# Moving the rotation's last parts and stores into the second attention block, and reordering VectorE's work in loading and the first chunk

**Trace summary.** How to read it: one execution, slowest core, us unless ns; L and a number is a source line. 1 busy time by engine, 2 the same in 40 slices (tenths; PEclk the granted TensorE clock), 3 DMA queues, 4 the chain that set the end, 5 groups by cost and what they waited for, 6 DMA issues and landing times. The chain is left out here.

```text
span 2138.6 us, 43645 instructions
## 1 busy us (share of the span) xinstructions
PE 2003.8 (94%) x16326; PEld 1248.5 (58%) x16326; DVE 1640.1 (77%) x2925; ACT 1345.5 (63%) x2591; POOL 511.8 (24%) x572
## 2 busy tenths in 40 slices
PE   4998989999999999998998999968999999999999
PEld 3887733333333333346887888853444444448898
DVE  6776699999999999927775544869999999927333
ACT  4444348888888888872444455643777777753544
POOL 2000142111141241241101211675321212122110
PEclk9999979999999999999999999986999999999999
DMA  4002953244345345122001000495556565420000
GB/s 149 1 0 103 322 75 53 46 72 87 68 82 97 69 71 94 46 56 89 0 0 65 1 0 1 132 292 81 92 99 116 102 118 97 88 60 26 25 20 30
DMA packets 124373, 161.62 MB, mean 76 GB/s; under 512 B 54668, under 2 KB 77900, under 8 KB 124180
## 3 DMA queue, kind: packets, MB, share of 16 engines
q1 hardware_dynamic: 106820, 119.14, 26.4%
q0 software_dynamic: 16256, 37.82, 6.6%
q10 hardware_dynamic: 1104, 2.10, 0.3%
HBM read 94.02 MB, written 63.70 MB: 74 GB/s over the span
## 5 line engine op out<-in xcount | busy, mean ns | idle before, releaser
L1604 ACT ACTIVATE att_probs<-att_s_exp 128x512 f32<-128x512 f32 (+3 forms) x1792 | 883.3, 551 | 203.3 <-PE att_s_exp L1504 172.1
L1637 DVE TENSOR_REDUCE maxes<-att_s_max 128x2 f32<-128x1024 f32 x640 | 771.6, 1222 | 32.3 <-PE att_s_max L1462 26.6
L1529 PE MATMUL att_o_ps<-att_probs,att_v_st 128*32 128x256 f32 (+2 forms) x6400 | 513.6, 393 | 10.1 <-ACT att_o_sb L1583 8.9
L1529 PEld LDWEIGHTS att_o_ps<-att_probs,att_v_st 128*32 128x32 f32 x6400 | 127.1, 108 | 254.4 <-issue 136.8
L1631 DVE CUSTOM_DVE_ANT_0 att_s_max<-att_s_max,mask_q 128x384 f32<-128x384 f32 (+3 forms) x512 | 235.4, 523 | 23.3 <-PE att_s_max L1462 20.9
L1504 PE MATMUL att_s_exp<-first_q,first_k 64*128 64x512 f32 (+3 forms) x672 | 177.7, 470 | 1.2 <-DMA first_q<-att_m_parts 0.6
L1462 PE MATMUL att_s_max<-first_k,first_q 62*128 62x512 f32 (+3 forms) x672 | 145.7, 432 | 35.3 <-DVE neg_max L1616 18.9
L1504 PE MATMUL att_s_exp<-w_lo,w_hi 64*128 64x512 f32 x640 | 164.6, 498 | 1.0 <-DMA w_lo<-att_m_parts 1.0
L1712 POOL TENSOR_TENSOR att_m_parts<-m_turned,att_zeros 32x128 fp32r<-32x128 f32 x64 | 29.0, 454 | 497.1 <-ACT m_turned L1572 360.4
L1504 PEld LDWEIGHTS att_s_exp<-w_lo,w_hi 64*128 64x128 f32 x640 | 63.1, 183 | 133.6 <-ACT att_probs L1604 123.6
L1504 PEld LDWEIGHTS att_s_exp<-first_q,first_k 64*128 64x128 f32 x672 | 78.5, 188 | 100.8 <-ACT att_probs L1604 88.6
(11 more groups left out here) (327 smaller groups left out, 4389.8 us busy)
## 6 DMA issues: line engine op xcount, KB each, us to landing
attention_rows<-att_o_sb POOLq DMA_DIRECT2D x64, 256.0 KB, 4.5
output_wide<-attention_weights POOLq DMA_DIRECT2D x36, 256.0 KB, 5.4
first_q<-q_parts SPq DMA_DIRECT2D x132, 64.0 KB, 5.3
first_k<-k_parts SPq DMA_DIRECT2D x66, 128.0 KB, 4.6
q_parts<-qkv_parts SPq DMA_DIRECT2D x16, 512.0 KB, 4.6
k_parts<-qkv_parts SPq DMA_DIRECT2D x16, 512.0 KB, 4.1
v_rows<-qkv_vt SPq DMA_DIRECT2D x16, 512.0 KB, 4.4
att_v_raw<-v_rows SPq DMA_DIRECT2D x32, 256.0 KB, 6.2
```

Source lines behind the costliest of these rows:

```text
L1529: mm = pe.matmul(o_ps[j * VW:(j + 1) * VW, cols], v_st[:, it.par, kt, j, :], probs[:, step % 2, j, cols], start=kt == 0 and opens, stop=st ...
L1604: act.activation(probs[:, step % 2, j, q0:512], s_exp[:, plan.bank[place], q0:512], ACT.Exp, scale=1.0 if causal else 0.25).then_inc(s["ex ...
L1637: v.tensor_reduce(maxes[:, qc, :, pairs, qt - 4 * qc, kc], banks, AX.X, ALU.max).then_inc(s["max_done"], 1)
```

**Old kernel.**

| | before |
|---|---|
| median of 3 runs | 2143.07 us (2140.38 to 2144.63) |
| profiled execution | 2140.35 us, span 2138.6 us |
| PE busy | 2003.8 us, 94% |
| DVE busy | 1640.1 us, 77% |
| ACT busy | 1345.5 us, 63% |
| POOL busy | 511.8 us, 24% |
| longest PE wait between 1360 and 1460 us | 16.5 us, L1462 on neg_max L1616 |

**Reference program.**

```python
x = x + 0.5 * L0_ffn(layernorm(x))      # gated, 768 hidden, int8 weights
x = x + L0_attn(layernorm(x))           # 16 heads of 16, first key's share changed
x = x + 0.5 * L0_ffn(layernorm(x))
x = x + 0.5 * L1_ffn(layernorm(x))      # gelu, 1024 hidden
x = x + L1_attn(layernorm(x))           # rotation of q and k, causal softmax
x = x + 0.5 * L1_ffn(layernorm(x))
```

```python
q = _rope((x @ Wq.T).reshape(b, n, H, HD).transpose(0, 2, 1, 3))
k = _rope((x @ Wk.T).reshape(b, n, H, HD).transpose(0, 2, 1, 3))
v = (x @ Wv.T).reshape(b, n, H, HD).transpose(0, 2, 1, 3)
scores = jnp.einsum('bhqd,bhkd->bhqk', q, k) * SCALE + add_mask
out = jnp.einsum('bhqk,bhkd->bhqd', jax.nn.softmax(scores, axis=-1), v)
```

**Modification.** In the rotation stage the last two pairs' splits (n = 14 and 15: chunk 7's q and k) and the stores of pairs 13, 14 and 15 leave the block and are done at the beginning of the attention block: first parts and stores by ScalarE, second parts by GpSimd. V's stores are issued by ScalarE instead of SyncE, chunk 7's in the attention block. The attention block waits for the stores later, and its tiles are allocated in another order. In the loading stage VectorE computes the low part of the first weight, which GpSimd did. In the first feed-forward stage's first chunk the statistics of three chunks are computed in two halves each, the first ahead of the wait for the high part, and ScalarE's root and VectorE's reciprocal steps come one f and one f later.

```diff
-def statistics(v, E, c):
-    for t in range(CT):
+def statistics(v, E, c, tiles=range(CT)):
+    for t in tiles:
...
             normalise(v, E, 0, 0, s)
+            v.wait_ge(s["hi"], 1)
+            split.lo(v, 0)
             for i in range(len(jobs)):
                 largest(i)
...
-            for i in range(len(jobs)):
+            for i in range(1, len(jobs)):
                 p.wait_ge(s["cast"], i + 1)
...
-                    if f == max(2, rest_at) and first:
+                    if f == rest_at + 1 and first:
                         norm_root(act, E, s["ln_var"], s["ln_std"], REST)
...
+                    if f < len(unmeasured) and first:
+                        v.wait_ge(E.x_in[unmeasured[f]], 16)
+                        statistics(v, E, unmeasured[f], range(CT // 2))
                     v.wait_ge(s["h_hi"], c * F + f + 1)
...
                     if f < len(unmeasured) and first:
-                        v.wait_ge(E.x_in[unmeasured[f]], 16)
-                        statistics(v, E, unmeasured[f])
+                        statistics(v, E, unmeasured[f], range(CT // 2, CT))
...
-                    if f == 4 and first:
+                    if f == max(4, rest_at + 2) and first:
...
+        def send_v(act, c):
+            act.wait_ge(s["vt_ready"], c * 2 + 2)
+            act.dma_start(E.v_dram[c * CHUNK:(c + 1) * CHUNK, :].rearrange("(t p) f -> p t f", p=P),
+                          vt[:, c % 2, :, :]).then_inc(v_out[c % 2], 16)
...
-                first_parts(KINDS * c)
+                if c < CHUNKS - 1:
+                    first_parts(act, KINDS * c)
                 store_v(c)
-            first_parts(PAIRS_IN_ALL - 1)
-            act.wait_ge(s["p2_last"], 2)
-            store_parts(act, CHUNKS - 1, KINDS - 1, (0,))
...
-            second_parts(p, PAIRS_IN_ALL - 2, s["p2_ready"])
...
             rotate(v, PAIRS_IN_ALL - 1, s["rotated_last"])
-            second_parts(v, PAIRS_IN_ALL - 1, s["p2_last"])
...
+                for n in range(KINDS * c, min(KINDS * c + KINDS, PAIRS_IN_ALL - 3)):
+                    sp.wait_ge(s["p2_ready"], n + 1)
+                    store_parts(sp, c, n % KINDS)
...
+        def last_first_parts(act):
+            first_parts(act, PAIRS_IN_ALL - 2)
+            first_parts(act, PAIRS_IN_ALL - 1)
+            send_v(act, CHUNKS - 1)
+            act.wait_ge(s["p2_last"], 1)
+            store_parts(act, CHUNKS - 2, 1)
+            for n in (PAIRS_IN_ALL - 2, PAIRS_IN_ALL - 1):
+                act.wait_ge(s["p2_ready"], n)
+                store_parts(act, CHUNKS - 1, n % KINDS)
+
+        def last_second_parts(p):
+            second_parts(p, PAIRS_IN_ALL - 2, s["p2_ready"])
+            second_parts(p, PAIRS_IN_ALL - 1, s["p2_ready"])
...
@@ attention_stage, SyncE
-            stores_landed(sp)
-            for number in range(E.early, SETS):
+            if causal:
+                for stored in E.first_v_out:
+                    sp.wait_ge(stored, 16)
+            else:
+                stores_landed(sp)
+            for number in range(E.early, SETS - causal):
                 put_ones(sp, E, number, E.st_sem["ones_in"])
...
                     put_max(it, 1)
+                    if first and causal:
+                        stores_landed(sp)
+                        put_ones(sp, E, SETS - 1, E.st_sem["ones_in"])
...
@@ attention_stage, ScalarE
+                if causal:
+                    E.rest_of_rope[0](act)
                 turns = 0
...
+                if causal:
+                    stores_landed(act)
                 each_iteration(act, body)
...
@@ attention_stage, GpSimd
+            if causal:
+                E.rest_of_rope[1](p)
+                fill(range(2))
+                for number in range(E.early, SETS - 1):
+                    clear_pads(p, E, number)
...
+                if causal:
+                    split_max(It(0, 0), 0)
+                    stores_landed(p)
+                    fill(range(2, FILLS))
+                    put_values(It(0, 0), False)
+                    clear_pads(p, E, SETS - 1)
```

More of the change, by code:

```diff
@@ L866, in rotate, with store_parts @@
             eng.tensor_tensor(odd, with_cos[:, n % 2, 1, :], with_sin[:, n % 2, 0, :], ALU.add).then_inc(done, 1)
-        def store_parts(eng, c, kind, halves):
-            for half in halves:
+        def store_parts(eng, c, kind):
+            for half in range(KD):
                 for part in range(PARTS):
@@ L873, in store_parts, with first_parts @@
                     eng.dma_start(rows[half], parts[:, c % 2, kind * KD + half, part, :].bitcast(F32)).then_inc(parts_out[c % 2], 16)
+        def first_parts(act, n):
+            c, kind = n // KINDS, n % KINDS
+            if kind == 0 and c >= 2:
+                act.wait_ge(parts_out[c % 2], c // 2 * (16 * QK * PARTS))
+            act.wait_ge(*((s["rotated_last"], 2) if n == PAIRS_IN_ALL - 1 else (s["rotated"], 2 * n + 2)))
+            act.activation(parts[:, c % 2, kind * KD:(kind + 1) * KD, 0, :], turned_qk[:, n % 2, :, :],
+                           ACT.Copy).then_inc(s["p1_ready"], 1)
+        def send_v(act, c):
+            act.wait_ge(s["vt_ready"], c * 2 + 2)
+            act.dma_start(E.v_dram[c * CHUNK:(c + 1) * CHUNK, :].rearrange("(t p) f -> p t f", p=P),
+                          vt[:, c % 2, :, :]).then_inc(v_out[c % 2], 16)
         def second_parts(eng, n, done):
@@ L923, in normalise_on_scalar @@
                 ins.then_inc(s["xn_ready"], 1)
[L925 to L931, removed]
             def store_v(c):
@@ L938, in store_v @@
                     act.activation(vt[:, c % 2, 2 * q:2 * q + 2, :], v_ps[:, 2 * q:2 * q + 2, :], ACT.Copy).then_inc(s["vt_ready"], 1)
+                if c < CHUNKS - 1:
+                    send_v(act, c)
             act.wait_ge(s["means"], 1)
@@ L942, in _ @@
                 if c:
-                    first_parts(KINDS * c - 1)
+                    first_parts(act, KINDS * c - 1)
                 if c < CHUNKS - 1:
@@ L1023, in _ @@
             sp.wait_ge(E.st_sem["ones_in"], 2 * 16 * E.early)
+        def last_first_parts(act):
[10 more added lines that the diff above has]
+            second_parts(p, PAIRS_IN_ALL - 1, s["p2_ready"])
+        E.rest_of_rope = last_first_parts, last_second_parts
+        E.first_v_out = v_out
         E.landing = [(parts_out[par], 16 * QK * PARTS * CHUNKS // 2) for par in range(2)] + [(v_out[par], 16 * CHUNKS // 2) for par in range(2)]
@@ L1330, in ps, with add_set @@
             return ctx.enter_context(nc.psum_tensor(f"{name}_{n}", shape, F32))
-        for i in range(E.early, SETS):
+        def add_set(i):
             E.q_st.append(as_queries(tiles.pop() if tiles else sb(f"q_st{i}", [P, 2 * S], F32R)))
             E.k_st.append(as_keys(tiles.pop() if tiles else sb(f"k_st{i}", [P, 2 * S], F32R)))
-        q_st, k_st = E.q_st, E.k_st
+        for i in range(E.early, SETS - 1):
+            add_set(i)
         v_raw = sb("v_raw", [P, 2, QT, GH * HD], F32)
-        v_st = sb("v_st", [P, 2, QT, GH, VW], F32)
-        probs = sb("probs", [P, 2, GH, 512], F32)
         maxes, neg_max, m_turned = E.maxes, E.neg_max, E.m_turned
@@ L1341, in attention_stage @@
         zeros = sb("zeros", [KC * UROWS, P], F32)
+        key_mask = sb("key_mask", [P, QT, GH], F32)
+        probs = sb("probs", [P, 2, GH, 512], F32)
         o_sb = sb("o_sb", [P, KC, 512], F32)
-        key_mask = sb("key_mask", [P, QT, GH], F32)
+        add_set(SETS - 1)
+        v_st = sb("v_st", [P, 2, QT, GH, VW], F32)
+        q_st, k_st = E.q_st, E.k_st
         s_max = ps("s_max", [P, MBUFS, 2, 512])
@@ L1354, in attention_stage @@
         M_DMAS = 2 * MROWS
-        fills = [(v_st[:, :, :, :, :], 0.0), (key_mask[:, :, :], 1.0), (zeros[:, :], 0.0),
-                 (v_st[:, :, :, :, HD:HD + 1], 1.0)]
+        fills = [(zeros[:, :], 0.0), (key_mask[:, :, :], 1.0), (v_st[:, :, :, :, :], 0.0), (v_st[:, :, :, :, HD:HD + 1], 1.0)]
         if not causal:
@@ L1689, in _, with fill @@
         def _(p):
[L1690 to L1695, removed]
+            def fill(numbers):
+                for n in numbers:
+                    p.memset(*fills[n]).then_inc(s["constants"], 1)
+                    p.wait_ge(s["constants"], n + 1)
+            if causal:
[3 more added lines that the diff above has]
+                    clear_pads(p, E, number)
+            else:
+                stores_landed(p)
+                fill(range(FILLS))
+                for number in range(max(E.early, 1), SETS):
+                    clear_pads(p, E, number)
             def path(plan):
@@ L1731, in add_bias @@
                     p.wait_ge(s["biased"], c + 1)
-                put_values(It(0, 0), False)
-                split_max(It(0, 0), 0)
+                if causal:
+                    split_max(It(0, 0), 0)
+                    stores_landed(p)
+                    fill(range(2, FILLS))
+                    put_values(It(0, 0), False)
+                    clear_pads(p, E, SETS - 1)
```

(3 more changed lines are left out.)

**Effect.** Run time went down by 0.58%.

| | before | after |
|---|---|---|
| median | 2142.31 us (4 runs, 2140.38 to 2144.63) | 2130.26 us (4 runs, 2128.71 to 2131.12) |
| ratio, 95% interval | | 0.9942 (0.9925 to 0.996) |
| span of the profiled execution | 2138.6 us | 2128.0 us |
| TensorE's longest wait at the edge between rotation and attention | 16.5 us | 4.3 us |

What follows compares the result with a forecast made beforehand. TensorE's 16.5 us wait at the rotation-attention edge, held by SyncE's last stores, was the target; 11.2 (edge) + 1.3 (loading) + 2.0 (first chunk) = 14.5 us off 2143.1 gave 2128.6, say 2129 us, range 2122 to 2136.

Steps and rivals of the forecast that it cites:

- The edge: Between rotation and attention: block ends near 1429.6 us without SyncE's last stores, attention opens near 1430.5, 11.2 us earlier.
- the front: Loading and the first feed-forward stage's first chunk together: 1.3 us and about 2 us gained.
- the half of the last rotation: VectorE's second half of pair 15's rotation: 0.7 us instead of 2.83 once GpSimd's split of pair 14 leaves the block.
- the work moved behind the edge would hide there: Attention's opening: ScalarE free at 1443 to 1452 us, its copy a few us late, first exponentials not held.
- The feared case: ScalarE's 13 issues stretch to 3 us each, stores land near 1475 us, attention waits: 2149 us; chance of slower 0.03.
- Loading: Loading stage: VectorE's 8-column product freed of 3.1 us, low part taken over costs about 1.8: 1.3 us gained.
- The first chunk: First chunk: half a chunk's statistics fill VectorE's idle 0.70 us at three f: about 2 us, with the root's later place.
- the root's later place: First chunk: ScalarE's root coming later, counted within the about 2 us gain, with no size of its own.

**Why the prediction was right, and where it was not.**

**The main cause.** The kernel is 12.05 us faster (2142.31 to 2130.26 us) because the attention block opens earlier: 5.52 us instead of 17.35 behind VectorE's last maximum in the rotation stage, at 1430.39 instead of 1441.70 us from the span's start. TensorE's wait there fell from 16.5 to 4.3 us. No engine can start a block before all have ended the one before, and that end had been SyncE's issue of the last stores at 1440.97 us, while VectorE was done at 1434.0. With the last splits and store issues put back inside the rotation block, all else of the change kept, the kernel took 2142.99 us (10 runs), a ratio to before of 1.0001 (0.9992 to 1.0011). With only the rotation and attention part of the change it took 2131.37 us (4 runs). So it is the place of that work, not the queue that issues it nor attention's new order, that makes the gain.

**The edge, put at 11.2 us (block's end near 1429.6 us, opening near 1430.5): right.** VectorE's last instruction of the block ended at 1430.03 and the opening came at 1430.39. That the times themselves agree so closely is luck: they were read from the kernel before and left out the 3.3 us that the front was to gain, and in the trace after none of that gain was left there, the last maximum even coming 0.5 us later. From that maximum on the edge gave 11.8 us, and TensorE's wait shrank by 12.2. The prediction said that the half of the last rotation took 2.83 us only because GpSimd's split ran beside it and would fall to 0.7; it fell to 0.68, and with that split alone put back a half took 2.66 us again and the edge was 1.98 us longer. VectorE's instruction reads two SBUF tiles and so does GpSimd's. By the Trainium skill, SBUF — State Buffer, section "Who interferes with whom", a VectorE instruction with two SBUF inputs and a GpSimd instruction that reads SBUF exclude each other, and which of them came first decides who blocks. The traces agree on both counts: VectorE's 128x8 product, begun 0.13 us after GpSimd's low part, took 3.31 us instead of 0.17 in the kernel before, and in the kernel after it was GpSimd's low part, begun 0.44 us after VectorE's, that was stretched, from 3.44 to 4.61 us.

**That the work moved behind the edge would hide there: right.** ScalarE was predicted free between 1443 and 1452 us and was free at 1444.86. The turned maxima were ready at 1440.2 and copied at 1444.91, 4.7 us late, and that cost nothing: the first scores still came 28.3 us after the opening, paced by VectorE's maxima, against 28.7 before. The feared case, issues of 3 us each and stores landed near 1475 us, was far off: the issues took 1.1 us each, and GpSimd's wait for the landed stores was over by 1449.38.

**Loading, put at 1.3 us: right in size**, 1.45 us by the end of its block. VectorE's product fell from 3.31 to 0.17 us and the low part it took over costs 1.75.

**The first chunk, put at 2 us, "with the root's later place": this step failed.** It gave 0.12 us (a lead of 1.45 us at the start of the chunk, 1.57 at the second chunk's first product). A chunk has six products of VectorE, f = 0 to 5. Half a chunk's statistics did fill VectorE's idle 0.70 us: its products came every 2.65 us instead of 3.30, and at VectorE's last product of the chunk the lead was 3.38 us, 1.9 more than at its start, just as forecast. What took the gain back is a part of the change that the prediction gave no price: VectorE's reciprocal steps moved by one f too, to behind the chunk's last low part. There they stood right ahead of the second chunk's normalisation, which began 2.40 us after that low part; with root and reciprocal at their old places it began 0.61 us after it, and the lead at the second chunk was 3.06 us, that is 1.6 us from the halves. The root's later place, which was to help, puts two table loads of 1.28 us between one high part and the next gate, but by the rows it neither won nor lost: 3.38 us of lead at the last product, against 3.07 with the root at its old place. It wasn't tried alone. By the same rows the reciprocal steps (1.28 us) would have had room at f = 4, where the root was there at 46.74 us and VectorE stood idle 2.81 us, until 48.74; that wasn't tried either. The Trainium skill, ScalarE: Activation LUTs, section "What ACT_TABLE_LOAD costs", has 1283 ns for the load itself, which the rows' 1.28 us bears out.

**Two costs were missing from the sum.** V's issue on ScalarE cost the rotation stage 0.4 to 0.6 us (VectorE's wait for ScalarE's high part near 1414 us was 3.63 us before, 4.19 after, and 3.82 with V issued by SyncE). And the table for exponentials is loaded later. These are ScalarE's rows of the timeline of the kernel before:

```profile
1468.58 1.28 ACT L1604 ACT_TABLE_LOAD   x1
1471.38 3.20 ACT L1604 ACTIVATE att_probs<-att_s_exp 128x512 f32<-128x512 f32 x6 [1.52 <-PE att_s_exp L1504]
```

and after:

```profile
1459.80 1.28 ACT L1630 ACT_TABLE_LOAD   x1 [2.89 <-PE att_s_exp L1528]
1461.09 2.98 ACT L1630 ACTIVATE att_probs<-att_s_exp 128x512 f32<-128x512 f32 x6
```

Before, the load ran while ScalarE waited for the first scores; after, it begins only once they are there. From opening to first exponential it is 30.7 us instead of 29.7. In TensorE's matmuls, matched by their order in the two traces, 0.7 us of the lead was lost there for good (11.65 us at 1470 us, 10.93 at 1485). That ScalarE's new wait for the landed stores, which stands just ahead of the first exponential, moves the load is my reading; it wasn't tried alone. The wait as such held nothing, as the stores had landed by 1449.38 us, and the kernel with the work inside the block, which has the same wait, shows the same order (load at 1472.64, first exponential at 1473.94 us). So do all six kernels with that wait, while in the two without it, the kernel before and the one with only the front changed, the load comes at once behind ScalarE's second copy of turned maxima.

**So 14.5 us predicted, 12.05 measured.** The edge was put at 11.2 us; TensorE's wait shrank by 12.2, of which 0.7 was given back at the first exponentials. The front was put at 3.3 us. It gave 1.57 us in its own rows, and none that can be measured: changed alone, it left the kernel at a ratio of 1.0000 (0.9987 to 1.0012). In the two traces, matching TensorE's matmuls by their order, the kernel after was 1.58 us ahead at 181 us, 1.20 at 284 us and 0.24 us behind at 334 us. In between lies the first attention block, where the granted clock rose later. The windows of the kernel before (us, PE busy, granted clock, DMA share, GB/s):

```profile
292.00:296.00 4.00, 4.00 (x22) 0.50 0.01 4
296.00:300.00 4.00, 4.00 (x36) 0.77 0.00 0
300.00:304.00 4.00, 4.00 (x40) 1.00 0.00 0
```

and after:

```profile
292.00:296.00 4.00, 4.00 (x22) 0.50 0.02 4
296.00:300.00 4.00, 4.00 (x26) 0.50 0.00 0
300.00:304.00 4.00, 4.00 (x39) 1.00 0.00 0
```

TensorE was busy throughout in both, but between 296 and 300 us the kernel before already ran part of the time at 2.4 GHz and the one after still at 1.2. Such a loss does not need the front's change. The kernel with only rotation and attention changed, whose loading and first feed-forward stages are those of the kernel before, lost 1.05 us against it in the same place (granted clock 0.50 between 296 and 300 us), and 1.5 us more already between 168 and 172 us, where the granted clock was 0.86 (170 to 180 us) against 1.00. And with root and reciprocal at their old places 2.4 us of the lead were still there at 1400 us. What stays open is how much of the front's lead is left on the average of many runs; it is less than these runs can tell from nothing.

**What to carry to other kernels.**

Where every engine waits at a stage's edge, look for the engine that ends last there, also the one that only issues DMAs, and carry its work over the edge to an engine that idles at the start of the next stage; it hides as long as the next stage's opening is paced by another. Issue time of DMAs is work to be placed like any other: 13 issues were 13.8 us of ScalarE here. When one step of a chain is moved, look at each step behind it that moves along, and at what comes right after its new place: here the root's move by itself cost nothing by the rows, and the 1.28 us of reciprocal steps, moved along with it to just ahead of the next chunk's normalisation, took back 1.8 of the 1.9 us that the halves had won.

**What the runs showed of the hardware.**

An issue of the same kind of store took from 0.74 us (ScalarE, two in 1.47 us, kernel before) over 0.8 us (12 on ScalarE, the work inside the rotation block) and about 1.1 us (the same 12 in attention, beside SyncE's loads) to 1.46 us (SyncE's last two, kernel before). SyncE's own issues of staged operands, 0.42 us in the kernel before, took 0.65 to 1.22 us in the kernel after while ScalarE issued its stores beside them, and 0.42 us again with those stores issued ahead of attention. So issues beside another queue's were longer, but that is not all of it: SyncE's last two of 1.46 us began 2.5 us after ScalarE's last issue had ended (1435.52 to 1438.05 us). No run took this apart.

Which of two instructions is stretched when VectorE and GpSimd meet changes with small shifts in time: before, it was the second half of the rotation (2.83 us), with pair 14's split put back the first (2.66 us).
